# Expert stage of a graph block with routed experts: four row buffers, TensorE waiting on the landings itself, and a loop turned by one up group

### What is the reference?

```python
def _L1_conv_ref(hidden_states, gate_w, w1, w2, w3):
    x = jnp.transpose(hidden_states, (0, 2, 3, 1)).reshape(-1, c)      # 4096 tokens x 256
    logits = x @ gate_w.T
    probs = jax.nn.softmax(logits.astype(jnp.float32), axis=-1)
    rw, sel = jax.lax.top_k(probs, TOP_K)
    rw = rw / jnp.sum(rw, axis=-1, keepdims=True)
    combine = jnp.sum(jax.nn.one_hot(sel, E, dtype=x.dtype) * rw[..., None], axis=1)
    out = jnp.zeros_like(x)
    for e in range(E):
        h = jax.nn.gelu(x @ w1[e].T, approximate=False) * (x @ w3[e].T)
        out = out + combine[:, e:e + 1] * (h @ w2[e].T)
    return jnp.transpose(out.reshape(b, *space, c), (0, 3, 1, 2))

x = x + _L0_conv_ref(_gn(x), ...)
x = x + _L1_conv_ref(_gn(x), L1_conv_gate_w, L1_conv_w1, L1_conv_w2, L1_conv_w3)
```

### What was edited?

SyncE now keeps four row buffers instead of two, and signals no landings: TensorE waits on the four landing semaphores itself. TensorE's loop is turned: a step is now row transpose, down, hidden transpose, up, so that the loop's end and the read of the expert numbers lie behind an up group; the first three up groups stand ahead of the loop. Seven expert numbers are packed into a word, and the tables have 79 columns. The stage runs 71 tiles, the largest number that can be needed, and the other engines' loops are fitted to that number.

```diff
@@ -37,7 +37,9 @@
 TILES = 2 * TOKENS // P + E
 EPS = 1e-5
 BITS = E.bit_length() - 1
-AHEAD = 6
+AHEAD = 7
+RUN = 2 * TOKENS // P + E - 1
+SLOTS = 4
 START = 2
 
 
...
@@ -215,7 +218,7 @@
             names = " ".join("abcd"[:len(shape)])
             return a.rearrange(f"p ({names}) -> p {names}", **dict(zip(names.split(), shape)))
 
-        xt = over_xT(2, ROW)
+        xt = over_xT(SLOTS, ROW)
         xc = over_xT(2, C, P)
         gl = over_xT(2, C, P)
         hh = over_xT(2, C, P)
@@ -251,7 +254,7 @@
 
         v_tb = sem("v_tb"); tables = sem("tables"); fill_rows = sem("fill_rows"); fill_ready = sem("fill_ready"); fill_done = sem("fill_done")
         
-        d_ym = sem("d_ym"); c_ld = [sem("c_ld0"), sem("c_ld1")]; c_in = sem("c_in"); c_tr = sem("c_tr"); c_xc = sem("c_xc"); c_up = sem("c_up")
+        d_ym = sem("d_ym"); c_ld = [sem(f"c_ld{i}") for i in range(SLOTS)]; c_tr = sem("c_tr"); c_xc = sem("c_xc"); c_up = sem("c_up")
         c_gl = sem("c_gl"); c_h = sem("c_h"); c_ht = sem("c_ht"); c_hc = sem("c_hc"); c_dn = sem("c_dn"); c_y = sem("c_y"); c_dd = sem("c_dd")
         c_de = sem("c_de"); c_di = sem("c_di")
         c_st = [sem(f"c_st{i}") for i in range(4)]; c_out = sem("c_out")
@@ -308,22 +311,23 @@
                 r = sp.value_load(itab[0:1, 1, bass.ds(t, 1)], min_val=0, max_val=E * CAP)
                 sp.dma_start(xt[:, q], xrows[bass.ds(r, P), :]).then_inc(c_ld[q], 16)
 
-            load_tile(0, 0)
-            load_tile(1, 1)
-            with sp.Fori(0, TILES // 2 - 1) as i:
-                for q in range(2):
-                    sp.wait_ge(c_ld[q], 16 * (i + 1))
-                    sp.sem_inc(c_in, 1)
-                    sp.wait_ge(c_tr, 2 * i + (q + 1))
-                    sp.wait_ge(c_de, 2 * i + (q + 1))
-                    load_tile(2 * i + (q + 2), q)
-            for q in range(2):
-                sp.wait_ge(c_ld[q], 16 * (TILES // 2))
-                sp.sem_inc(c_in, 1)
+            def refill(t, q):
+
+                sp.wait_ge(c_tr, t - (SLOTS - 1))
+                sp.wait_ge(c_de, t - (SLOTS - 1))
+                load_tile(t, q)
+
+            for q in range(SLOTS):
+                load_tile(q, q)
+            with sp.Fori(0, RUN // SLOTS - 1) as i:
+                for q in range(SLOTS):
+                    refill(SLOTS * i + (q + SLOTS), q)
+            for t in range(RUN // SLOTS * SLOTS, RUN):
+                refill(t, t % SLOTS)
 
 
             for q in range(4):
-                sp.wait_ge(c_st[q], 16 * (TILES // 4))
+                sp.wait_ge(c_st[q], 16 * ((RUN + 3 - q) // 4))
             def load_d(b, q):
                 sp.dma_start(yy[:, q, 0], y_v[:, 0, b]).then_inc(d_ld[q], 16)
                 sp.dma_start(yy[:, q, 1], y_v[:, 1, b]).then_inc(d_ld[q], 16)
@@ -593,17 +597,19 @@
             pe.wait_ge(ld_m, 32)
             pe.wait_ge(tables, 1)
 
-            def transpose_rows(t, q):
-                pe.wait_ge(c_in, t + 1)
+            def transpose_rows(t, k, turns):
+
+                pe.wait_ge(c_ld[k % SLOTS], 16 * (turns + 1))
                 pe.wait_ge(c_xc, t + START - 1)
                 for c in range(C):
-                    last = nc.tensor.transpose(bank[q][:, c * P:(c + 1) * P], xt[:, q, c * P:(c + 1) * P], ident)
+                    last = nc.tensor.transpose(bank[k % 2][:, c * P:(c + 1) * P],
+                                               xt[:, k % SLOTS, c * P:(c + 1) * P], ident)
                 last.then_inc(c_tr, 1)
 
-            def experts(t, n):
+            def experts(t):
 
                 v = pe.value_load(itab[0:1, 0, bass.ds(t, 1)], min_val=0, max_val=E ** AHEAD - 1)
-                return [(v >> (BITS * k)) & (E - 1) for k in range(n)]
+                return [(v >> (BITS * k)) & (E - 1) for k in range(AHEAD)]
 
             def up(t, q, e):
                 pe.wait_ge(c_xc, t + (1 + START))
@@ -627,30 +633,28 @@
                     last = mm(bank[4 + q][:, 0:N], hT[:, q, f], w2[:, e, f], start=(f == 0), stop=(f == C - 1))
                 last.then_inc(c_dn, 1)
 
-            def step_c(t, q, e_up, e_down):
-                if e_up is not None:
-                    up(t + 1, 1 - q, e_up)
-                    transpose_rows(t + 2, q)
-                down(t - 1, 1 - q, e_down)
-                turn_hidden(t, q)
-
-            transpose_rows(0, 0)
-            e = experts(0, 2)
+            e = experts(0)
+            transpose_rows(0, 0, 0)
             up(0, 0, e[0])
-            transpose_rows(1, 1)
+            transpose_rows(1, 1, 0)
             up(1, 1, e[1])
-            transpose_rows(2, 0)
+            transpose_rows(2, 2, 0)
             turn_hidden(0, 0)
-            with pe.Fori(0, TILES // 4 - 1) as i:
-                e = experts(4 * i, AHEAD)
+            up(2, 0, e[2])
+            with pe.Fori(0, (RUN - 3) // 4) as i:
+                e = experts(4 * i)
                 for k in range(4):
-                    step_c(4 * i + (k + 1), (k + 1) % 2, e[k + 2], e[k])
-            e = experts(TILES - 4, 4)
-            step_c(TILES - 3, 1, e[2], e[0])
-            up(TILES - 1, 1, e[3])
-            step_c(TILES - 2, 0, None, e[1])
-            step_c(TILES - 1, 1, None, e[2])
-            down(TILES - 1, 1, e[3])
+                    t = 4 * i + (k + 1)
+                    transpose_rows(4 * i + (k + 3), k + 3, i + (k + 3) // SLOTS)
+                    down(4 * i + k, k % 2, e[k])
+                    turn_hidden(t, (k + 1) % 2)
+                    up(4 * i + (k + 3), (k + 3) % 2, e[k + 3])
+            e = experts(RUN - 3)
+            for k in range(3):
+                t = RUN - 3 + k
+                down(t, t % 2, e[k])
+                if k < 2:
+                    turn_hidden(t + 1, (t + 1) % 2)
 
 
             with pe.Fori(0, B // 2) as i:
@@ -833,12 +837,13 @@
             gelu(0, 0)
             gelu(1, 1)
             copy_hidden(0, 0)
-            with act.Fori(0, (TILES - 2) // 2) as i:
+            with act.Fori(0, (RUN - 2) // 2) as i:
                 step_c(2 * i + 1, 1)
                 step_c(2 * i + 2, 0)
-            copy_y(TILES - 2, 0)
-            copy_hidden(TILES - 1, 1)
-            copy_y(TILES - 1, 1)
+            step_c(RUN - 2, (RUN - 2) % 2)
+            copy_y(RUN - 2, (RUN - 2) % 2)
+            copy_hidden(RUN - 1, (RUN - 1) % 2)
+            copy_y(RUN - 1, (RUN - 1) % 2)
 
 
             def weigh_first(b):
@@ -938,14 +943,13 @@
 
             for q in range(3):
                 put_rows(q, q)
-            with pool.Fori(0, TILES // 4 - 1) as i:
+            with pool.Fori(0, (RUN - 3) // 4) as i:
                 for q in range(4):
                     put_rows(4 * i + (q + 3), (q + 3) % 4)
                     pool.wait_ge(c_st[q], 16 * (i + 1))
                     pool.sem_inc(c_out, 1)
-            put_rows(TILES - 1, 3)
             for q in range(4):
-                pool.wait_ge(c_st[q], 16 * (TILES // 4))
+                pool.wait_ge(c_st[q], 16 * ((RUN + 3 - q) // 4))
 
 
         @block.vector
...
@@ -1374,14 +1378,14 @@
             step(V.tensor_scalar(itab[:, 1], tb3[:, 4], float(E * CAP), None, ALU.min))
             step(V.tensor_scalar(pk[:, 0], tb3[:, 0], float(E - 1), None, ALU.min))
 
-            n2, n4, n6 = TILES - 1, TILES - 3, TILES - 5
+            n2, n4, n6, n7 = NT - 1, NT - 3, NT - 5, NT - 6
             def packed(out_, high, low, n):
                 step(V.scalar_tensor_tensor(out=out_, in0=high, scalar=float(E ** n), in1=low, op0=ALU.mult, op1=ALU.add))
             packed(pk[:, 1, 0:n2], pk[:, 0, 1:n2 + 1], pk[:, 0, 0:n2], 1)
             packed(pk[:, 2, 0:n4], pk[:, 1, 2:n4 + 2], pk[:, 1, 0:n4], 2)
-            packed(pk[:, 0, 0:n6], pk[:, 1, 4:n6 + 4], pk[:, 2, 0:n6], 4)
-            step(V.tensor_copy(itab[:, 0, 0:n4], pk[:, 2, 0:n4]))
-            step(V.tensor_copy(itab[:, 0, 0:n6], pk[:, 0, 0:n6]))
+            packed(pk[:, 3, 0:n6], pk[:, 1, 4:n6 + 4], pk[:, 2, 0:n6], 4)
+            packed(pk[:, 4, 0:n7], pk[:, 0, 6:n7 + 6], pk[:, 3, 0:n7], 6)
+            step(V.tensor_copy(itab[:, 0, 0:n7], pk[:, 4, 0:n7]))
             step.close()
             dve.sem_inc(tables, 1)
 
@@ -1389,16 +1393,17 @@
             dve.sem_inc(c_xc, START)
             dve.sem_inc(c_h, START)
 
-            def copy_x(t, q):
+            def copy_x(t, k):
+                q, m = k % 2, k % SLOTS
                 dve.wait_ge(c_tr, t + 1)
                 dve.wait_ge(c_up, t + START - 1)
                 V.tensor_copy(xc[:, q].rearrange("p c k -> p (c k)"), bank[q][:, 0:C * P]).then_inc(c_xc, 1)
 
                 dve.wait_ge(c_di, t + 1)
-                V.tensor_scalar(dn[:, 0, t % 4], xt[:, q, N + 1:N + 2], tb3[:, 0, bass.ds(t, 1)], float(TOKENS),
+                V.tensor_scalar(dn[:, 0, m], xt[:, m, N + 1:N + 2], tb3[:, 0, bass.ds(t, 1)], float(TOKENS),
                                 ALU.not_equal, ALU.mult).then_inc(c_dd, 1)
                 dve.wait_ge(c_dd, t + 1)
```

(25 more changed lines are left out.)

### Where does the old version spend its time?

The page is one execution under the profiler, slowest core; times in us unless marked ns, Lnnn a source line. Parts: engine busy times, 40 slices in busy tenths (PEclk is TensorE's granted clock), DMA queues, the critical chain, the costliest instruction groups (busy, mean ns, idle before and its releaser), DMA issues. The chain is left out here.

```text
span 748.2 us, 13145 instructions
## 1 busy us (share of the span) xinstructions
PE 587.2 (78%) x2520; PEld 372.1 (50%) x2521; DVE 429.4 (57%) x1895; ACT 251.6 (34%) x626; POOL 208.3 (28%) x267
## 2 busy tenths in 40 slices
PE   0556669999999999999983328999999999999343
PEld 0333337766666666666661114555555555555222
DVE  6666423778989888888888633232332333232255
ACT  0312224454545444444422102232232322232232
POOL 1000000114333333333455321333333333333100
PEclk9866659999999999999995559999999999999655
DMA  8900000000000000000000141222222222221496
GB/s 262 401 8 0 0 1 1 0 1 30 30 29 28 28 28 28 28 28 28 28 30 29 57 107 57 71 78 71 77 73 80 70 77 76 75 80 54 136 306 231
DMA packets 36439, 52.82 MB, mean 71 GB/s; under 512 B 4669, under 2 KB 31552, under 8 KB 36160
## 3 DMA queue, kind: packets, MB, share of 16 engines
q1 hardware_dynamic: 24960, 30.99, 13.2%
q0 software_dynamic: 6528, 16.86, 6.5%
q10 hardware_dynamic: 4928, 4.72, 1.9%
HBM read 30.32 MB, written 23.27 MB: 72 GB/s over the span
## 5 line engine op out<-in xcount | busy, mean ns | idle before, releaser
L612 PE MATMUL bank<-w,xT 128*128 x288 | 139.2, 606 | 14.9 <-DVE xT L1406 12.4
L1395 DVE COPY xT<-bank 128x256 f32<-128x256 f32 x72 | 30.6, 425 | 165.6 <-PE bank L600 163.6
L935 POOL DMA_INDIRECT yrows<-xT,dest x72 | 70.4, 978 | 169.4 <-ACT xT L821 163.1
L492 PE MATMUL bank<-work 128*128 128x256 f32 x384 | 94.5, 389 | 0.0
L904 POOL DMA_INDIRECT xrows<-xtok,slot x64 | 64.1, 1001 | 82.2 <-DVEq L1292 67.5
L892 POOL TENSOR_TENSOR yg<-work,sml 128x512 f32<-128x512 f32 x16 | 18.0, 1125 | 223.7 <-DVE work L1202 223.7
L627 PE MATMUL bank<-w,xT 128*128 x288 | 76.4, 388 | 1.3 <-ACT xT L826 1.3
L612 PEld LDWEIGHTS bank<-w,xT 128*128 128x128 f32 x288 | 49.5, 192 | 54.8 <-issue 54.8
L492 PEld LDWEIGHTS bank<-work 128*128 128x128 f32 x384 | 71.3, 193 | 9.3 <-issue 0.8
L815 ACT ACTIVATE xT<-bank 128x256 f32<-128x256 f32 x72 | 27.7, 385 | 113.8 <-PE bank L612 113.8
L627 PEld LDWEIGHTS bank<-w,xT 128*128 128x128 f32 x288 | 49.0, 190 | 9.4 <-issue 5.7
(11 more groups left out here) (205 smaller groups left out, 1061.0 us busy)
## 6 DMA issues: line engine op xcount, KB each, us to landing
xT<-xrows SPq DMA_DIRECT2D x72, 129.0 KB
xT<-yrows SPq DMA_DIRECT2D x32, 256.0 KB, 4.0
xs<-x_in SPq DMA_DIRECT2D x4, 1024.0 KB, 6.4
w<-w13t_in SPq DMA_DIRECT2D x1, 4096.0 KB, 15.2
out<-xT ACTq DMA_DIRECT2D x16, 256.0 KB, 3.8
w<-w2t_in SPq DMA_DIRECT2D x1, 2048.0 KB, 19.4
yrows<-xT,dest POOLq DMA_INDIRECT x72, 2.4
xrows<-xtok,slot POOLq DMA_INDIRECT x64
```

The lines of the kernel that those rows point to most:

```text
L492: last = mm(bank[6][:, h * N:(h + 1) * N], z[:, p, c, k, h], A[:, p, c, k], start=(c == 0 and k == 0), stop=(c == C - 1 and k == K - 1))
L612: last = mm(bank[2 + q][:, :], xc[:, q, c], w13[:, e, c].rearrange("p w n -> p (w n)"), start=(c == 0), stop=(c == C - 1))
L935: pool.indirect_dma_start(yrows, bass.IndirectOffsetOnAxis(ap=dest[:, q], axis=0), yo[:, q], None, bounds_check=2 * TOKENS - 1, oob_is_err ...
L1395: V.tensor_copy(xc[:, q].rearrange("p c k -> p (c k)"), bank[q][:, 0:C * P]).then_inc(c_xc, 1)
```

### How fast was the old version?

| | before |
|---|---|
| median of three runs (lowest to highest) | 752.15 us (751.39 to 752.87) |
| span of the profiled execution | 748.2 us |
| TensorE matmul busy in the span | 587.2 us (78%) |
| TensorE busy from 520 to 600 us, in the expert stage | 75.41 of 80 us, granted clock 1.00 |
| GpSimd, VectorE, ScalarE busy there | 27.60, 24.87, 23.97 us |

### What was predicted before the run?

TensorE was taken to set the expert stage's pace: 17 turns at 1.68 us less (28.6 us) plus 3 us for one tile, less some 3 us reserve, gives 28 us saved: 724 us expected, 8 times in 10 between 717 and 737.

### Faster or slower?

The edit saved 4.1% of the run time.

The changed kernel takes 720.59 us (719.21 to 722.04, four runs) against 751.77 us before (750.63 to 752.87, four runs): 31.2 us less, ratio 0.9589, 95% interval 0.956 to 0.9618. The span of the profiled execution fell from 748.2 to 717.4 us.

The account below looks back on a forecast made before the run.

Parts of the forecast that it names:

- the shortest step in the old trace: Expert stage, TensorE: a step with nothing to wait for takes 3.02 us; both waiting steps should fall to it from 3.44.
- 17 turns of the four-step loop at 1.68 us each: Expert stage, TensorE's loop: four steps take 12.08 us in place of 13.76, 28.6 us saved over 17 turns.
- one tile of 3 us: Expert stage: running one tile fewer saves another 3 us.
- a reserve of some 3 us: Expert stage: some 3 us left for a row transpose that still loses its early weight load behind the loop's turn.
- The wait's cause: Row transposes wait for SyncE's relayed landing, 3.44 against 3.02 us; removing the relay and loading three tiles ahead ends this.
- starts only when the up group has ended: Row transpose on TensorE: its weight load starts only after the up group, not during it.
- the split into two separate costs: TensorE's loop: two waiting steps fall from 3.44 to 3.02 us; separately, an up group covers most of the turn's 0.74 us.
- The rival to the other side: TensorE's loop: turn doesn't overlap, next transpose loses its early load (7 us), waits stay, tile gives 3 us: 756 us; slower 0.04.

### Why was the prediction right, and which step of it was wrong?

- The main cause of the 31.2 us is that TensorE no longer waits for a signal that SyncE relays. Taken away alone, with two buffers, the old loop and 72 tiles, the relay gave back 26.5 us (753.28 to 726.79 us).
- The sum was right: 724 us were forecast and 720.59 measured. The forecast took the shortest step in the old trace, 3.02 us, as what every step would take: 17 turns of the four-step loop at 1.68 us each and one tile of 3 us, 31.6 us, less a reserve of some 3 us. Measured steps are 3.02 to 3.03 us, a turn takes 12.09 in place of 13.76 us, and 31.2 us were gained. The reserve, for a row transpose that loses its early weight load behind the loop's end, wasn't needed: that load starts 1.34 us into the up group, hardly later than the 1.29 us of other steps.
- The wait's cause was named only in part. That the change starts each load three tiles ahead was given as a reason beside the relay, but with two buffers in place of four the changed kernel takes 720.16 us, and its steps 3.02 to 3.03 us. So the rows were not late; the signal was. SyncE passed tile t's landing on only after VectorE's operation on tile t-1 and the load issued behind it; where SyncE's own loop ended in between, one tile in two, TensorE's weight load came 1.89 us after that operation's end, too late.
- That the transpose's weight load "starts only when the up group has ended" was read rightly, but the up group's end was not what it waited for. It followed SyncE's signal: with two buffers, the relay and the turned loop, VectorE's release came 0.1 us earlier against the up group, and the weight load 1.76 in place of 1.86 us into it. The Trainium skill, page "TensorE: Matmul & The Clock Gate", section "Step-by-step: what each phase is for", says that weight loads are pulled ahead of matmuls in flight when the row groups don't conflict or the load goes to the background weight buffer; the trace of the changed kernel, where no signal is missing, agrees: the row transpose's weight load starts 1.29 us into an up group of 1.88 us.
- The step that failed is the split into two separate costs, some 14 us of waits for the relay and 0.74 us a turn for the loop's end. The loop's end cost 0.74 us only because of the relay: with the relay gone and the loop left where it was, the same step took 3.09 us, 0.07 more than the others; without the relay, turning the loop added 1.5 us in the times, which their intervals don't separate from nothing. The traces show why. From the loop's branch to the next up group TensorE's instruction stream took about 1.7 us with the relay and without it. Without it, the branch came while the up group still ran, with 1.8 us of matmuls ahead; with it, the stream had stood at the row transpose for the late signal, and the branch came with 1.0 us of matmuls left.
- The sum was right in spite of this split because the change makes both repairs at once. By the split, taking the relay away alone would have gained some 14 us; it gained 26.5.
- Two repairs of one loss do not add up. In the changed kernel with two buffers, taking the relay away is worth 8.5 us with the loop turned (728.64 to 720.16 us). With the loop turned back it is worth about 18 us (10.9 us below the kernel before with the relay, 29.1 without it and with four buffers). In the same way, turning the loop is worth about 12 us with the relay and 1.5 without.
- By steps, taking the relay away alone shortens a turn from 13.76 to 12.15 us: 0.84 us of waits, 0.67 of the loop's end and 0.10 in the step behind it, 27.4 us in 17 turns, against 26.5 measured. The tile is 3.02 us by the steps; with the relay gone, 71 tiles in place of 72 (together with two more buffers and the changed loops of the other engines) took another 2.8 us off (ratios to the kernel before of 0.9646 and 0.9609), which agrees.
- The rival to the other side (756 us, waits that stay and a turn that doesn't overlap) had neither of its conditions: no regular step of the changed kernel waits.

### What carries over to other kernels?

When an idle gap is put down to an engine that only passes on a landing, look at what that engine does in order ahead of the signal before adding buffers, and try letting the consumer await the transfer's own semaphore. The shortest step in the trace was a good price for a step without waits here; but don't give each gap a cause of its own, since a late signal can show up a second time at the loop's end. Whether it does can be read from the branch and register instructions in the trace: see how many matmuls still lie ahead when the loop's branch comes.

### What did the runs show of the hardware?

- The end of TensorE's four-step loop with its read of expert numbers takes about 1.7 us of the instruction stream, from the branch to the next up group. It costs 0.07 us where 1.8 us of matmuls lie ahead of it, and 0.74 us where a late signal left 1.0 us of them.
- In the kernel before, that read took a median of 0.50 us; in the same kernel without the relay, 0.30. Why is not shown.
- A buffer number computed from a running tile number went with a register instruction of 0.057 us and 0.11 us more (0.35 against 0.24 us) between the starts of two small VectorE operations.
